# One transformer layer on eight cores: exponentials as stationary operand, h1 and the down projection token-major, finer first loads and later constants

## The chip, the cores and the metric

The kernel runs on the 8 cores of one Trainium2 chip. Each core computes its own 1024 query tokens and exchanges nothing with the others. The metric is the device time of the slowest core in microseconds (us), as a median over executions. An execution of the kernel before takes 2266.26 us (median of 3).

Each core has a matrix engine (TensorE, PE in the profile; its weight loads are PEld), a vector engine (VectorE, DVE), a scalar engine for activation functions (ScalarE, ACT), a general one (GpSimd, POOL) and SyncE (SP), which here only issues DMAs. Matmuls read SBUF and write PSUM, which has 8 banks of 512 fp32 columns.

## The reference

One layer: attention with 16 query heads in 4 key-value groups, a layer norm, a gated feed-forward net with Hadamard transforms (`fwht`) around its weights, and a second layer norm.

```python
q = jnp.einsum('bse,hed->bhsd', x, Wq) + bq      # B=2, S=4096, E=2048, H=16, D=128
k, v = ...                                        # G=4 groups, repeated 4 times
scores = where(causal, -inf, q k^T / sqrt(D));  attn = softmax(scores)
x = _layernorm(x + attn @ v)                      # h1
x_ = fwht(x * SU_ug) / 64                         # over 2048
x_ = silu(x_ @ W_gate.T * s_g) * (x_ @ W_up.T * s_u)   # 8192 wide
x_ = fwht(x_ * SU_dp) / 64                        # over 8192
x = _layernorm(x + x_ @ W_down.T * s_d)
```

## The kernel before, in words

Core c of a batch takes every fourth token from c on, 1024 tokens in two halves `hf` of 512. Everything is feature-major: a tile has 128 features on the partitions and tokens along the free axis. Matmuls are bf16 with fp32 sums. All of them are written through the helper `mm` (L168). The program is written by hand, each engine's queue in program order; `p.inc` gives a token of a semaphore, `p.w` makes an engine wait for it.

1. **Keys and values.** For 8 blocks of 512 tokens, 4 matmul groups for K and 4 for V, each of 16 matmuls 128x512. The first loads of x, Wk and Wv come in quarters (L209), from fp32 in DRAM to bf16 in SBUF on POOL's queue. `evac_k` (ACT, L250) and `evac_v` (DVE, L255) move the sums to SBUF. Ahead of all this the vector engine makes the constants (L225 to L242): it waits for `cst` and then for `cw`, the small matrices, which are queued behind x blocks 1 and 2 on POOL's queue (L222).
2. **Attention.** A head has 8 steps in half 0 and 16 in half 1, 24 in all; a step is two key tiles. `emit_S` makes scores (keys stationary) in two of four banks, ACT takes the exponential of both at once (L416), DVE masks the diagonal (L421). Three steps later `emit_O` multiplies V (stationary) with the exponentials (moving), four steps later `emit_D` a matrix of ones with the same exponentials, which puts the denominators on all 128 partitions. Only the columns from `cs` on are computed, 64 fewer for each diagonal step. Between them `run_items` puts the query projection of a later head (32 matmuls a head, one bank, 7) and the first Hadamard stage `f1` (one a half). At the end of a half ACT makes the reciprocal by Ln and Exp (L454, L456), DVE multiplies, adds x and casts (`half_out`: L463, L466, L470), POOL adds up sums and squares for the layer norm (L473 to L479), and h1 goes to DRAM. Heads 14 and 15 run as (14,0), (15,0), (14,1), (15,1).
3. **Up and gate.** 64 feature blocks times two halves, each 32 matmuls and one Hadamard matmul (`stage1`), whose output goes through DMA to its place in `bt` (L677).
4. **Down.** `second` (L768) is the second Hadamard stage, 64 matmuls and copies a half, DVE and ACT in turn; `down_mm` has the weight as stationary and 512 tokens of `bt` as moving operand. 16 feature blocks times 2 halves, each 64 matmuls. `down_out` adds the normed h1, stores to DRAM, and POOL gathers sums and squares (L815 to L824).
5. **End.** `norm2` sums over the partitions by fp32 matmuls with ones, makes scale and shift rows (128x512), and `final` applies them with two operations per tile, on DVE and every third on POOL (L879, L881), and stores. Half 0 is normed while the last down blocks of half 1 run; half 1 after them.

Of the kernel before, what the change touches and what calls it, by code (L numbers as in the profile page):

```python
# [10 lines left out]
F32 = mybir.dt.float32  # L11
# [6 lines left out]
T = 1024  # L18
# [3 lines left out]
NBLK = S // 512  # L22
CEXP = 30.0
# [32 lines left out]
O_SSQ2 = O_UN + 2 * K1
# [37 lines left out]
def build_nc():  # L94
# [6 lines left out]
    xq = din("xq", [KC, 128, T])  # L101
    WqT = din("WqT", [H, 128, KC * 128])
# [7 lines left out]
    WdownT = din("WdownT", [KC, 128, IC * 128])  # L110
# [4 lines left out]
    ws_dp = din("ws_dp", [128, KC])  # L115
# [4 lines left out]
    out = nc.dram_tensor("out", [KC, 128, T], F32, kind="ExternalOutput")  # L120
    scr_h1 = nc.dram_tensor("scr_h1", [KC, 128, T], F32, kind="Internal")
    scr_h2 = nc.dram_tensor("scr_h2", [KC, 128, T], F32, kind="Internal")

    with ExitStack() as stack:
# [3 lines left out]
        p.sem(*[f"xk{i}" for i in range(3)], *[f"x0{i}" for i in range(4)],  # L128
              *[f"x1{i}" for i in range(4)], *[f"wk{i}" for i in range(4)],
              *[f"wv{i}" for i in range(4)], "wq0", "wq1",  # L130
              *[f"xr{i}" for i in range(3)], *[f"hs{i}" for i in range(3)],
              *[f"f1{i}" for i in range(4)], *[f"ug{i}" for i in range(3)],
              *[f"b1{i}" for i in range(4)], *[f"wd{i}" for i in range(3)],
              "hr0", "hr1", "h2s0", "h2s1", *[f"fa{i}" for i in range(4)],
              *[f"fb{i}" for i in range(4)], *[f"o{i}" for i in range(4)])
# [16 lines left out]
        maskb, h128, st1, st2 = (sb(n, 128, BF16) for n in ("maskb", "h128", "st1", "st2"))  # L152
        ones_f = sb("ones_f", 128)
        a_b = sb("a_b", T)
        bvr = sb("bvr", G * D)
        sumx = sb("sumx", T)
        sqt = sb("sqt", HT)
        bqc, bkc = sb("bqc", H), sb("bkc", G)
        suug, sudp = sb("suug", KC), sb("sudp", IC)
        wsup, wsgt, wsdp = sb("wsup", IC), sb("wsgt", IC), sb("wsdp", KC)  # L160
        scombo, sgate, sdpe = sb("scombo", IC), sb("sgate", IC), sb("sdpe", KC)
# [10 lines left out]
        V = [vb(O_V + t * K1, 512) for t in range(S // 128)]  # L172
        xs = [vb(O_XS + i * 16 * K1, KC * 512) for i in range(3)]
        wk_sb, wv_sb = vb(O_T2, KC * 512), vb(O_T2 + 16 * K1, KC * 512)
        xqb = vb(O_XQ, KC * T)
        wq_sb = [vb(O_WQ + i * 4 * K1, KC * 128) for i in range(2)]
        hsu = [vb(O_HSU + c * 256, 128) for c in range(KC)]
        wm = [vb(O_WM + j * 256, 128) for j in range(KC)]
# [3 lines left out]
        tmp, lnb, rec = vf(O_TMP, HT), vf(O_LN, HT), vf(O_REC, HT)  # L182
        nmb = vb(O_NM, T)
        hb = [vb(O_HB + i * K1, HT) for i in range(2)]
        f1s = [vb(O_F1 + i * K1, HT) for i in range(4)]
        ssq = vf(O_SSQ, T)
        mean_t, var_t = vf(O_WQ, HT), vf(O_WQ + 2 * K1, HT)
# [9 lines left out]
        for dst, src in [(bkc, bk_col), (bvr, bv_row), (bqc, bq_col), (suug, su_ug),  # L197
                         (sudp, su_dp), (wsup, ws_up), (wsgt, ws_gate), (wsdp, ws_dp)]:
            cst = p.inc(sy.dma_start(dst[:, :], src[:, :]), "cst", 16)  # L199


        def piece(dst, src, q, name):
            n = KC * 512 // 4
# [4 lines left out]
        x0, x1, wkt, wvt = [], [], [], []  # L208
        for q in range(4):  # L209
            x0.append(piece(xs[0], xkv[0], q, "x0"))  # L210
            wkt.append(piece(wk_sb, WkT, q, "wk"))
            wvt.append(piece(wv_sb, WvT, q, "wv"))
        for q in range(4):
            x1.append(piece(xs[1], xkv[1], q, "x1"))
# [6 lines left out]
        for dst, src in [(maskb, mask_in), (h128, h128_in), (st1, st1_in), (st2, st2_in)]:  # L221
            cw = p.inc(gp.dma_start(dst[:, :], src[:, :]), "cw", 16)  # L222
# [5 lines left out]
        supad = sumx[:, 0:512].bitcast(BF16)  # L228
        z0 = p.inc(dv.memset(supad, 0.0), "dv")
        p.w(dv, cst)  # L230
        p.inc(dv.tensor_scalar(sgate[:, :], wsgt[:, :], C64R2, None, ALU.mult), "dv")
        t = p.inc(dv.tensor_scalar(scombo[:, :], wsup[:, :], C64R2, None, ALU.mult), "dv")
        p.inc(dv.tensor_scalar(sdpe[:, :], wsdp[:, :], C64R2, None, ALU.mult), "dv")
        p.w(dv, t, z0)
        p.inc(dv.tensor_tensor(scombo[:, :], scombo[:, :], sudp[:, :], ALU.mult), "dv")
        for h in range(8):
            sup_tok = p.inc(dv.tensor_copy(
                supad[:, h * 128 + h * 16: h * 128 + h * 16 + 16], suug[:, :]), "dv")
        p.w(dv, cw)
        for c in range(KC):  # L240
            hsu_tok = p.inc(dv.tensor_scalar(hsu[c], h128[:, :], suug[:, c:c + 1], None,
                                             ALU.mult), "dv")  # L242
# [10 lines left out]
        def evac_v(bk, tok, t_):  # L253
            p.w(dv, cst, tok)
            free[bk] = p.inc(dv.tensor_tensor(V[t_], bank(bk), bvr[:, :], ALU.add), "dv")  # L255
# [747 lines left out]
```

How the kernel before makes its waits and increments, by code:

```python
    def inc(self, inst, name, k=1):  # L78
        inst.then_inc(self.h[name], k)
        self.n[name] += k
        return (name, self.n[name])
# [1 line left out]
    def w(self, eng, *toks):  # L83
        for tok in toks:
            if tok is None:
                continue
            name, v = tok
            if self.met.get((id(eng), name), 0) >= v:
                continue
            self.met[(id(eng), name)] = v
            eng.wait_ge(self.h[name], v)
```

## Time and profile before

| | |
|---|---|
| median of 3 runs | 2266.26 us (2266.21 to 2551.1) |
| the profiled execution | 2265.65 us, its slowest core's span 2264.6 us |
| spans of the cores | 2256.1 to 2264.6 us |
| PE / DVE / ACT / POOL busy | 94% / 25% / 23% / 16% |
| PE matmuls | 10368 |
| start to first exponential | 278.93 us |
| attention | 278.93 to 814.7 us |
| last matmul of the down projection ends | 2217.9 us |

Busy shares are means over stages. PE's busy time overlaps itself: the profile gives a 128x512 matmul 380 ns, while in a dense stretch the next starts 216 ns later. So time is read from starts, and busy shares only tell where an engine idles. The slices of the page are 56.6 us each.

### The profile page before, as it was taken

How to read it: one execution, taken by the hardware profiler on the slowest of the kernel's cores; microseconds unless marked ns; L12 is line 12 of the kernel's file. 1: busy time of each engine (PE TensorE's matmuls, PEld its weight loads, DVE VectorE, ACT ScalarE, POOL GpSimd, SP SyncE). 2: the span in 40 equal slices, each digit the busy share in tenths (PEclk: the TensorE clock that was granted, in tenths of full speed). 3: DMA queues.
4: the chain of work that ended last, by engine and by line, in shares of the span. 5: the costliest groups of instructions: out<-in, count | busy, mean ns of one | idle time of the engine just before them, and what ended most of it. 6: DMA issues, size and time to landing. Idle time of an engine off the chain costs nothing.

```text
span 2264.6 us, 27275 instructions; the slowest of 8 cores (2256.1 to 2264.6 us)
## 1 busy us (share of the span) xinstructions
PE 2128.4 (94%) x10368; PEld 989.7 (44%) x10368; DVE 569.9 (25%) x972; ACT 519.9 (23%) x689; POOL 367.7 (16%) x397
## 2 busy tenths in 40 slices
PE   6699989899999899999999999999999999999992
PEld 2244444445444444444444444444444444444441
DVE  0110123233333452221222222222213611111127
ACT  0000166666767730000000000000002500000000
POOL 2000021222222210000000000000000022333334
PEclk9799999999999999999999999999999999999996
DMA  9576111222221306444544544444546355555445
GB/s 158 93 118 106 37 40 49 61 59 54 61 58 54 80 19 112 93 93 93 93 92 92 92 92 93 91 92 92 91 92 112 79 116 117 117 115 118 112 121 186
DMA packets 79439, 206.25 MB, mean 91 GB/s; under 512 B 11600, under 2 KB 32080, under 8 KB 76496
## 3 DMA queue, kind: packets, MB, share of 16 engines
q0 software_dynamic: 28848, 134.36, 33.5%
q1 hardware_dynamic: 50464, 70.15, 10.5%
q8 instruction: 86, 1.41, 0.2%
q14 instruction: 41, 0.34, 0.1%
HBM read 293.46 MB, written 24.38 MB: 140 GB/s over the span
## 4 chain that ended last, share of the span: by engine, by line
PE 85%; DVE 5%; ACT 3%; issue 2%; another core or an unknown queue 2%; DMA 2%; SPq 0%; DVEq 0%; POOL 0%; ACTq 0%; POOLq 0%
PE PS L168 85%; ACT AR L416 2%; DMA wsdp<-ws_dp 1%; DVE AR L879 1%; DVE AR L421 1%; DVE AR L881 1%; DMA AR<-AR 1%; DVE AR L343 1%; DVE AR L496 0%; ACT AR L454 0%; DVE AR L466 0%; DVE AR L463 0%; DVE AR L538 0%; SPq L199 0%
## 5 line engine op out<-in xcount | busy, mean ns | idle before, releaser
L168 PE MATMUL PS<-AR 128*128 128x512 bf16 (+4 forms) x9280 | 2023.9, 370 | 83.3 <-DVE AR L255 22.7
L168 PEld LDWEIGHTS PS<-AR 128*128 128x128 bf16 x9280 | 894.7, 98 | 1120.1 <-issue 126.7
L416 ACT ACTIVATE AR<-PS,negc 128x1024 bf16<-128x1024 f32 (+7 forms) x384 | 325.4, 863 | 185.3 <-PE PS L168 182.6
L712 ACT ACTIVATE AR<-PS,sgate 128x512 bf16<-128x512 f32 x128 | 88.0, 687 | 816.9 <-PE PS L168 816.9
L716 DVE SCALAR_TENSOR_TENSOR AR<-PS,scombo,AR 128x512 bf16<-128x512 f32 x128 | 96.1, 750 | 448.0 <-ACT AR L712 448.0
L168 PE MATMUL PS<-AR,ones_b 128*128 128x512 bf16 (+7 forms) x768 | 180.7, 317 | 3.0 <-ACT AR L454 1.8
L586 POOL DMA_DIRECT2D AR<-WupT x64 | 34.0, 531 | 812.8 <-PE PS L168 812.8
L672 DVE CAST AR<-PS 128x512 bf16<-128x512 f32 x128 | 88.5, 691 | 270.1 <-PE PS L168 270.1
L421 DVE TENSOR_TENSOR AR<-AR,maskb 128x128 bf16<-128x128 bf16 x256 | 84.7, 335 | 237.0 <-ACT AR L416 236.8
L796 DVE SCALAR_TENSOR_TENSOR AR<-PS,sdpe,AR 128x512 f32<-128x512 f32 x32 | 24.0, 750 | 328.2 <-PE PS L168 327.8
L473 POOL TENSOR_TENSOR sumx<-sumx,AR 128x512 f32<-128x512 f32 x32 | 48.0, 1500 | 338.2 <-DVE AR L466 338.2
L810 ACT ACTIVATE AR<-AR 128x512 f32<-128x512 f32 x2 | 1.3, 629 | 420.2 <-DVE AR L796 388.3
L168 PEld LDWEIGHTS PS<-AR,ones_b 128*128 128x128 bf16 x768 | 69.2, 98 | 60.4 <-issue 16.1
L168 PE MATMUL PS<-AR,st 128*128 128x512 bf16 x160 | 60.7, 386 | 6.7 <-DVE AR L538 3.5
L819 POOL TENSOR_TENSOR sumx<-sumx,AR 128x512 f32<-128x512 f32 x28 | 39.9, 1425 | 160.1 <-DVE AR L796 159.8
L250 ACT ACTIVATE AR<-PS,bkc 128x512 bf16<-128x512 f32 x32 | 21.7, 688 | 189.4 <-PE PS L168 189.3
L255 DVE TENSOR_TENSOR AR<-PS,bvr 128x512 bf16<-128x512 f32 x32 | 21.8, 690 | 169.5 <-PE PS L168 169.5
L168 PE MATMUL PS<-AR,h 128*128 128x512 bf16 x128 | 48.5, 379 | 1.8 <-DVE AR L716 1.8
L774 DVE CAST AR<-PS 128x512 bf16<-128x512 f32 x64 | 44.1, 691 | 13.5 <-PE PS L168 13.5
L777 ACT CAST AR<-PS 128x512 bf16<-128x512 f32 x64 | 37.4, 586 | 24.3 <-PE PS L168 24.3
L479 POOL TENSOR_TENSOR AR<-AR,sqt 128x512 f32<-128x512 f32 x32 | 40.4, 1264 | 5.2 <-POOL sqt L477 0.9
L824 POOL TENSOR_TENSOR AR<-AR 128x512 f32<-128x512 f32 x28 | 36.4, 1300 | 4.0
(72 smaller groups left out, 495.0 us busy)
## 6 DMA issues: line engine op xcount, KB each, us to landing
AR<-WupT POOLq DMA_DIRECT2D x64, 512.0 KB, 5.2
AR<-WgateT POOLq DMA_DIRECT2D x64, 512.0 KB, 8.8
AR<-WdownT POOLq DMA_DIRECT2D x16, 2048.0 KB, 15.3
AR<-AR SPq DMA_DIRECT2D x256, 64.0 KB, 4.9
scr_h<-AR SPq DMA_DIRECT2D x61, 256.0 KB, 3.1
AR<-scr_h SPq DMA_DIRECT2D x61, 256.0 KB, 8.1
AR<-xkv POOLq DMA_DIRECT2D x6, 2048.0 KB, 22.2
AR<-WqT POOLq DMA_DIRECT2D x16, 512.0 KB, 5.8
```

Of the source, the lines that this page charges most:

```text
L168: return pe.matmul(o, lhsT, rhs, start=start, stop=stop, skip_group_check=True)
L416: et = p.inc(ac.activation(ebuf[:, :, cs:], sps[:, :, cs:], AF.Exp, bias=negc[:, 0:1], scale=INV_SQRT_D), "ac")
L421: mt = p.inc(dv.tensor_tensor(ebuf[:, :, cs:cs + 64], ebuf[:, :, cs:cs + 64], mask2, ALU.mult), "dv")
L473: ssum[0][hf] = p.inc(gp.tensor_tensor(sumx[:, hf * HT:(hf + 1) * HT], sumx[:, hf * HT:(hf + 1) * HT], sl, ALU.add), "pl")
L479: ssum[1][hf] = sq_tok[0] = p.inc(gp.tensor_tensor(ssq[:, hf * HT:(hf + 1) * HT], ssq[:, hf * HT:(hf + 1) * HT], sqt[:, :], ALU.add), "pl")
L672: free[bk] = t_ = p.inc(dv.tensor_copy(b1[s_], bank(bk)), "dv")
L712: at = p.inc(ac.activation(gsl[k], bank(2 + k), AF.Silu, bias=0.0, scale=sgate[:, c:c + 1]), "ac")
L716: t_ = p.inc(dv.scalar_tensor_tensor(av[k], bank(k), scombo[:, c:c + 1], gsl[k], ALU.mult, ALU.mult), "dv")
L774: ps_free[bk] = p.inc(dv.tensor_copy(bts(hf, j), bank(4 + bk)), "dv")
L777: ps_free[bk] = p.inc(ac.copy(bts(hf, j), bank(4 + bk)), "ac")
L819: acc_tok[0][hf] = p.inc(gp.tensor_tensor(sum2[:, cols], sum2[:, cols], dst, ALU.add), "pl")
L824: acc_tok[1][hf] = p.inc(gp.tensor_tensor(ssq2[:, cols], ssq2[:, cols], sq2, ALU.add), "pl")
```

## The change

- **Attention output.** The exponentials become the stationary operand, 128 tokens of one key tile at a time, and V with a column of ones beside each group's 128 columns (`VW` = 130 apart) is the moving one, 129 columns. The result has tokens on the partitions and the denominator in column 128. `emit_D` goes. Token tiles wholly ahead of the keys are left out; where a tile is half ahead, a memset zeroes 64 columns of the exponentials. The four token tiles of a half share two banks; the score banks stay, and items now take banks 6 and 7 in turn.
- **End of a half.** `out_bank`, once a bank: reciprocal of 128x2, two fused multiply-adds with x (token-major `xtok`), a cast, `bn_stats`. Then 4 matmuls with the identity transpose h1 for `f1`. ACT's Ln and Exp of 128x512 and all of POOL's sums go.
- **First norm.** `bn_aggr` gives mean and variance per token as columns; diagonal matrices and two fp32 matmuls with ones spread them to rows for the feature-major Hadamard stage.
- **Down projection.** `bt` tiles of 128 tokens are stationary and the weight moves: feature chunks of 256, 512, 512, 512, 256. Weights come in 32 pieces of 1 MB in six places. In chunk 0 both `second` streams run beside it, half 1 sixteen feature steps behind half 0. The last chunk goes token tile by token tile, each normed and stored when it is done.
- **Start.** x block 0, Wk and Wv in eighths; constants made on DVE after block 2; the 16-column matmuls after block 4.

```diff
-        for q in range(4):
-            x0.append(piece(xs[0], xkv[0], q, "x0"))
+        for q in range(8):
+            x0.append(piece(xs[0], xkv[0], q, 8, "x0"))
...
-        p.w(dv, cw)
-        for c in range(KC):
-            hsu_tok = p.inc(dv.tensor_scalar(hsu[c], h128[:, :], suug[:, c:c + 1], None,
+        def small_constants():
...
             if b == 2:
+                small_constants()
...
+        def emit_mask(i):
+            n, h, hf, P, r, cs, first, last = steps[i]
+            if r < 0:
+                return
+            ebuf = eb[i % 6].rearrange("p (k q) -> p k q", k=2)
+            if r % 2:
+                p.w(dv, kv_done, o_tok[i - 6] if i >= 6 else None)
+                p.inc(dv.memset(ebuf[:, :, cs - 64:cs], 0.0), "dv")
...
         def emit_O(i):
-            for k2 in range(2):
-                kt = 2 * P + k2
-                inst = mm(bank(ob, cs), V[kt][:, (h // 4) * 128:(h // 4 + 1) * 128],
-                          eb[i % 6][:, k2 * 512 + cs:(k2 + 1) * 512],
-                          first and k2 == 0, last and k2 == 1)
+            for q in range(max(r, 0) // 2, 4):
+                if first and q % 2 == 0:
+                    p.w(pe, o_free[q // 2])
+                for k2 in range(2):
+                    kt = 2 * P + k2
+                    g = h // 4
+                    inst = mm(PS[:, 2048 + o_off[q]: 2048 + o_off[q] + D + 1],
+                              eb[i % 6][:, k2 * 512 + q * 128: k2 * 512 + (q + 1) * 128],
+                              V[kt][:, g * VW: g * VW + D + 1],
+                              first and k2 == 0 and q % 2 == 0, r == 2 * q + 1 and k2 == 1)
-        def emit_D(i):
-            for k2 in range(2):
-                inst = mm(bank(6, cs), ones_b[:, :], eb[i % 6][:, k2 * 512 + cs:(k2 + 1) * 512],
-                          first and k2 == 0, last and k2 == 1)
...
+        def out_bank(n, h, hf, ob, tok):
+            p.w(dv, tok, rcp_free[ob])
+            t_ = p.inc(dv.reciprocal(...
+            for a, q in enumerate(qs):
+                h1t = p.inc(dv.scalar_tensor_tensor(
+                    sl, ops[:, a, 0:D], rcp[:, 2 * ob + a: 2 * ob + a + 1], sl, ALU.mult,
+                    ALU.add), "dv")
+            o_free[ob] = rcp_free[ob] = h1t
...
-                run_items(i, 0.75 + 1.25 * (512 - cs) / 512)
+                run_items(i, 1.15 + 0.55 * (512 - steps[i][5]) / 512)
...
+        LAG2, SKEW = 3, 16
+        for c in range(4):
+            lag = LAG2 if c == 0 else 0
+            for i in range(IC + SKEW + lag):
+                if c == 0:
+                    for hf in range(2):
+                        if 0 <= i - SKEW * hf < IC:
+                            ev[hf][i - SKEW * hf] = second(hf, i - SKEW * hf)
+                for g in range(2):
+                    f = i - lag - SKEW * g
+                    if 0 <= f < IC:
+                        group(c, g, f)
...
+        def final(t, tok):
+            F = fb[t]
+            h2t = h2_make(NT * 4 + t, F[:, W3:E], tok)
+            s_ = h2_stats(t, 4, F[:, W3:E], h2t)
...
+            lo = p.inc(ac.activation(F[:, 0:896], F[:, 0:896], AF.Identity,
+                                     bias=nmr2[:, t:t + 1], scale=r2[:, t:t + 1]), "ac")
+            hi = p.inc(dv.tensor_scalar(F[:, 896:E], F[:, 896:E], r2[:, t:t + 1],
+                                        nmr2[:, t:t + 1], ALU.mult, ALU.add), "dv")
...
+        for t in range(NT):
+            for f in range(IC):
+                inst = down_mm(4, t, f)
+            tok = p.inc(inst, "pe")
+            final(t, tok)
```

PE's queue in full-width steps of half 1, before. The pairs that wait for `ac` are scores, `ones_b` marks the denominators, the others are outputs and query projection:

```order
L168 MATMUL PS<-AR 128x512 [waits ac]
L168 MATMUL PS<-AR 128x512 x3
L168 MATMUL PS<-AR,ones_b 128x512 x2
L168 MATMUL PS<-AR 128x512 x2
L168 MATMUL PS<-AR 128x512 [waits ac]
L168 MATMUL PS<-AR 128x512 x3
```

The same steps in the changed kernel, and then the turn of a half, where the fifth output matmul of its first step waits for DVE:

```order
L179 MATMUL PS<-AR 128x129 x8
L179 MATMUL PS<-AR 128x512 x2
L179 MATMUL PS<-AR 128x512 [waits ac]
L179 MATMUL PS<-AR 128x512
...
L179 MATMUL PS<-AR 128x512 [waits ac]
L179 MATMUL PS<-AR 128x512
L179 MATMUL PS<-AR 128x129 x4
L179 MATMUL PS<-AR 128x129 [waits dv]
L179 MATMUL PS<-AR 128x129 x3
```

Two outputs and two denominators of 512 columns have become eight of 129.

DVE's queue at the end of a half, before (L463 to L470 are the output, L496 the copy of `f1`):

```order
L421 TENSOR_TENSOR AR<-AR,maskb 128x2x64 [waits ac] x11
L463 TENSOR_TENSOR AR<-PS,AR 128x512 [waits pe]
L466 TENSOR_TENSOR AR<-AR 128x512 [waits dv]
L470 CAST AR<-AR 128x512 [waits dv]
L421 TENSOR_TENSOR AR<-AR,maskb 128x2x64 [waits ac] x2
L496 CAST AR<-PS 128x512 [waits pe,f13]
```

and in the changed kernel (L447 the zeroing, L449 the mask, L513 and L523 copies of the transpose and of `f1`, L472 to L490 `out_bank`):

```order
L447 MEMSET AR 128x2x64
L449 TENSOR_TENSOR AR<-AR,maskb 128x2x64 [waits ac]
L513 CAST AR<-PS 128x512 [waits pe]
L472 RECIPROCAL rcp<-PS 128x2 [waits pe]
L479 SCALAR_TENSOR_TENSOR AR<-PS,rcp,AR 128x128 [waits dv]
L479 SCALAR_TENSOR_TENSOR AR<-PS,rcp,AR 128x128
L485 CAST AR<-AR 128x512 [waits dv]
L490 BN_STATS stat<-AR 128x6 x2
L449 TENSOR_TENSOR AR<-AR,maskb 128x2x64 [waits ac]
L369 TENSOR_SCALAR AR<-PS,bqc 128x512 [waits pe]
```

More and shorter instructions stand between two masks.

PE's queue where the down projection starts, before (`st` is the second Hadamard stage, `b10` and `b11` its input of half 0, `wd0` the weights):

```order
L168 MATMUL PS<-AR,h 128x512 [waits dv]
L168 MATMUL PS<-AR,st 128x512 [waits wd0,b10,b11]
L168 MATMUL PS<-AR,st 128x512 [waits dv]
L168 MATMUL PS<-AR,st 128x512 x2
L168 MATMUL PS<-AR 128x512 [waits dv]
```

and in the changed kernel, there and sixteen steps on:

```order
L179 MATMUL PS<-AR,h 128x512 [waits dv]
L179 MATMUL PS<-AR,st 128x512 [waits b10,b11]
L179 MATMUL PS<-AR,st 128x512 [waits dv]
L179 MATMUL PS<-AR,st 128x512 x2
L179 MATMUL PS<-AR 128x256 [waits dv,wd0]
...
L179 MATMUL PS<-AR,st 128x512
L179 MATMUL PS<-AR,st 128x512 [waits b12,b13,ac]
L179 MATMUL PS<-AR 128x256 x4
```

The wait for half 1's input (`b12`, `b13`) now stands behind 17 Hadamard matmuls and 13 groups of four 256-column matmuls instead of behind all of half 0.

## Rows read from the trace of the kernel before

**Rows 1.** The page: busy tenths of 40 slices, and PE's granted clock.

```profile
PE   6699989899999899999999999999999999999992
ACT  0000166666767730000000000000002500000000
PEclk9799999999999999999999999999999999999996
```

**Rows 2.** Waits, whole span: engine line <- releaser: us in total, times, longest.

```profile
PE PS L168 <- DVE AR L255: 23.6, 2, 22.7
PE PS L168 <- DMA AR<-WkT: 19.6, 4, 14.8
PE PS L168 <- DVE AR L343: 18.2, 15, 2.9
DVE AR L241 <- DMA st<-st_in: 42.8, 1, 42.8
```

**Rows 3.** Busy us by stretch: PE, PEld, DVE, ACT, POOL, then clock, DMA share, GB/s.

```profile
60.00:70.00 10.00, 0.00 (x0) 0.00 (x0) 0.00 (x0) 0.00 (x0) 0.00 (x0) 0.50 1.03 164
80.00:90.00 10.00, 10.00 (x44) 4.29 (x43) 0.00 (x0) 0.00 (x0) 0.00 (x0) 0.90 0.17 34
...
278.93:745.83 466.90, 433.13 (x2512) 222.83 (x2513) 158.87 (x364) 313.36 (x391) 114.74 (x103) 0.99 0.22 55
587.00:618.76 31.76, 30.25 (x180) 15.62 (x178) 11.60 (x26) 22.37 (x28) 8.12 (x7) 1.00 0.24 58
```

**Rows 4.** First quarter of x block 1, issued at 8.0 us: time to landing.

```profile
DMA to landing us min/median/max: 43.3/43.3/43.3
```

**Rows 5.** Exponentials (L416) alone by stretch: busy us and count, clock, DMA share, GB/s.

```profile
587.00:618.76 31.76, 20.32 (x24) 1.00 0.24 58
745.83:814.70 68.87, 39.88 (x48) 1.00 0.29 64
```

**Rows 6.** PE in order of time: start us, us, count; a pair of 128 columns, the end.

```profile
557.47 0.28 PE L168 MATMUL PS<-AR,ones_b 128*128 128x128 bf16 x2
557.58 0.59 PE L168 MATMUL PS<-AR 128*128 128x512 bf16 x2
...
2215.75 2.11 PE L168 MATMUL PS<-AR 128*128 128x512 bf16 x9
```

**Rows 7.** Groups by form: busy us, mean ns of one | idle before, releasers.

```profile
L168 PEld LDWEIGHTS PS<-AR 128*128 128x128 bf16 x9280 | 894.7, 98 | 1120.1 <-issue 126.7
L168 PE MATMUL PS<-AR,ones_b 128*128 128x512 bf16 x320 | 95.1, 379 | 3.0 <-ACT AR L454 1.8
L416 ACT ACTIVATE AR<-PS,negc 128x1024 bf16<-128x1024 f32 x160 | 176.1, 1113 | 109.8 <-PE PS L168 108.0
L421 DVE TENSOR_TENSOR AR<-AR,maskb 128x128 bf16<-128x128 bf16 x256 | 84.7, 335 | 237.0 <-ACT AR L416 236.8
L496 DVE CAST AR<-PS 128x512 bf16<-128x512 f32 x32 | 22.1, 690 | 14.3 <-PE PS L168 14.1
L241 DVE TENSOR_SCALAR AR<-h,suug 128x128 bf16<-128x128 bf16 x16 | 2.7, 249 | 42.8 <-DMA st<-st_in 42.8
```

**Rows 8.** Scatter of `bt` (L677), the last two before the down projection: landing.

```profile
DMA to landing us min/median/max: 13.5/16.4/19.3
```

**Rows 9.** DMA issues, whole span: KB each, median us to landing.

```profile
AR<-AR SPq DMA_DIRECT2D x256, 64.0 KB, 4.9
AR<-scr_h SPq DMA_DIRECT2D x61, 256.0 KB, 8.1
out<-AR SPq DMA_DIRECT2D x32, 256.0 KB, 2.9
```

**Rows 10.** In order of time around the start of the down projection, PE.

```profile
1741.59 1.87 PE L168 MATMUL PS<-AR,st 128*128 128x512 bf16 x4 [2.43 <-DMA AR<-AR]
```

**Rows 11.** In order of time at the end: start us, us, engine, line.

```profile
2226.93 2.04 PE L168 MATMUL PS<-sumx,ones_f 128*128 128x512 f32 x2 [9.07 <-POOL sumx L819]
...
2236.53 0.69 DVE L879 TENSOR_TENSOR AR<-AR 128x512 f32<-128x512 f32 x1
...
2260.99 0.69 DVE L881 TENSOR_TENSOR AR<-AR 128x512 f32<-128x512 f32 x1
```

More of the change, by code:

```diff
@@ L308, in build_nc @@
                     "xq", 16)
[L309 to L311 removed]
+            if b == 4:
+                p.w(pe, made["sup"], cw, free[7])
                 for h in range(8):
@@ L621, in build_nc @@
             if i < NS:
-                cs = steps[i][4]
-                run_items(i, 0.75 + 1.25 * (512 - cs) / 512)
-        while items or state["cur"]:
+                run_items(i, 1.15 + 0.55 * (512 - steps[i][5]) / 512)
+            if i >= LO:
+                n, h, hf, P, r, cs, first, last = steps[i - LO]
+                if r in (3, 7):
+                    out_bank(n, h, hf, r // 4, o_tok[i - LO])
+                if last:
+                    end_half(i - LO)
+            if i < NS:
+                emit_mask(i)
+        while items or fast or state["cur"]:
             run_items(10 ** 9, 4.0)
-        for k in sorted(due):
-            for fn in due.pop(k):
-                fn()
+        assert not due
         att_pe = ("pe", p.n["pe"])
@@ L917, in build_nc, with wd_part, acc_of @@
-        norm2(1, res)
-        for m in (KC - 1, KC - 2, *range(KC - 2)):
-            final(1, m)
-        p.w(sy, *[(f"o{i}", p.n[f"o{i}"]) for i in range(4)])
+                acc_free[bk] = p.inc(ac.copy(bts(hf, j), bank(bk)), "ac")
+            return acc_free[bk]
+        def wd_part(c, f):
+            w = CH_W[c]
+            k = CH_P[c] + f * w // 4096
+            lo = f * w % 4096
+            return k, wd[k][:, lo:lo + w]
+        def acc_of(c, t):
+            if c == 0:
+                return t // 2, 256 * (t % 2)
+            if c == 4:
+                return 4 + t % 4, 0
+            return (t + 4) % 8, 0
@@ new lines, in down_mm, with h2_stats @@
+        def down_mm(c, t, f):
+            bk, lo = acc_of(c, t)
+            k, wpart = wd_part(c, f)
+            p.w(pe, wd_tok[k])
+            if f == 0:
+                p.w(pe, acc_free[bk])
+            return mm(bank(bk, lo, lo + CH_W[c]), bts(t // 4, f, (t % 4) * 128,
+                                                      (t % 4 + 1) * 128), wpart,
+                      f == 0 and lo == 0, f == IC - 1)
+        st_pieces = 8
+        def h2_stats(t, c, tile, tok):
+            p.w(dv, tok)
+            for i in range(CH_W[c] // 256):
+                o_ = (t * st_pieces + CH_E[c] // 256 + i) * 6
+                t_ = p.inc(dv.bn_stats(stat[:, o_:o_ + 6], tile[:, i * 256:(i + 1) * 256]), "dv")
+            return t_
```

753 lines of the change are left out of this document (365 added, 388 removed).

## The prediction

> **What bounds the kernel now.** I read the page's slices first, then the waits, then attention and the end by stretch. The slices show PE at nine tenths nearly everywhere, dips only in the first two and the last [rows 1], so the change pays where it takes columns from PE and where PE stands still. The waits name the one long standstill, 22.7 us behind `evac_v` (L255), and behind DVE itself a DMA: L241 waits 42.8 us for the small matrices [rows 2]. In attention PE works 433 of 467 us while ACT's exponentials take 20.3 of a head's 31.76 us [rows 3, 5]: PE bounds, ACT is second. The last matmul ends at 2217.9 us (2215.75 + 2.11) [rows 6], the span at 2264.6: 46.7 us of tail.
>
> The unit of the sum is the spacing of matmuls. Nine of 512 columns take 2.11 us of which the last is 0.38, so (2.11 - 0.38) / 8 = 0.216 us each, 0.422 ns a column. Two of 128 columns start at 557.47 and the next matmul at 557.58, 0.055 us each [rows 6]. So short matmuls, at least two together, cost their columns only.
>
> **1. Start: -26 us.** Constants are made after block 2, when `cw` has long landed, so `evac_v` of block 0 no longer stands behind it: -22.7. During the standstill the clock fell to half and was back at 80 to 90 us, where 44 matmuls ran instead of 48: about 2 us with the ones before [rows 3]. Eighths instead of quarters let PE end block 0 some 2 us after the last of Wv instead of 3.5, but block 1 needs its first quarter of x, which lands at 8.0 + 43.3 = 51.3 us [rows 4] behind the same bytes; block 0 now ends at 51.9. So they give 0.6 and no more. POOL issues 12 more DMAs, ahead of x block 1, and the transfers are the limit there (share 1.03 [rows 3]): nothing. The 27 small operations moved behind block 2 take 16 x 0.25 + 11 x 0.2 = 6 us of DVE [rows 7]; block 3 first asks for DVE after 4 K groups and a V group, 80 matmuls or 17 us: hidden. Attention begins at 278.9 - 26 = 253.
>
> **2. Heads 0 to 13: -120 us.** A head's columns: scores 17,408 (unchanged), query projection 32 x 512 = 16,384, `f1` 1,024. Before, outputs and denominators take another 17,408 each, in all 69,632 or 29.4 us, of 31.76. After: outputs are 8 a full step, fewer on the diagonal, 40 in half 0 and 104 in half 1, 144 x 129 = 18,576 columns; transposes 8 x 128 = 1,024. In all 54,416 columns or 23.0 us.
> What one output matmul costs is the disputed price. Every one has its own stationary operand. Its bounds from rows: 0.055 us if loads hide as they do for the pair of 128 columns; 0.098 + 0.055 = 0.153 if each load (98 ns [rows 7]) stands in line. I take 0.055: in the pair the load of 98 ns did hide.
> The Trainium skill (TensorE: Matmul & The Clock Gate, "Back-to-back issue gap") says that a sustained stream of load and matmul pairs at 128 columns runs at about 81 ns each. By it the sum would be 2,304 x 0.026 = 60 us higher. The trace has pairs, no runs of eight, so neither is shown for a run.
> On top come waits. Late heads have 2.4 us (31.76 - 29.4), early ones more, 466.9 / 14 = 33.35 on average, mostly PE behind the copy of queries L343, 18.2 us in 15 waits [rows 2]: one bank for all items. Two banks end that. New is the wait for `out_bank`: reciprocal and two multiply-adds stand on DVE between the last output and the fifth output matmul of the next half; with 0.2 to 0.3 us each and as much between them, about 1.2 us against 1.0 us of PE work in between. I take 1.8 us of waits a head, so 24.8. ACT needs 20.3 of it, and loses Ln and Exp, so a full step is 1.23 us of PE (2 x 0.216, 8 x 0.055, 1.7 items) against 1.11 of ACT: PE still ends last, narrowly. DVE has 11.6 us a head now and gets some 5 more, over half full. 466.9 - 14 x 24.8 = 119.7.
>
> **3. Heads 14 and 15: -22 us.** They have no query projection to fill; 68.9 us now. S and O need 2 x 15.2 = 30.4 of PE and norm and Hadamard some 9, while 48 exponentials take 39.9 [rows 5]. ACT ends last; with 7 us for masks, the turn of halves and the last copies, 47.
>
> **4. Up, gate and down: +1 us.** Up and gate are the same matmuls. Down has the same columns: 1,536 matmuls at 0.216 and 1,024 of 256 at 0.108, as 2,048 at 0.216. POOL's sums become `bn_stats` on DVE: hidden, DVE has 13.8 us for four outputs. At its start the last scatters take 13.5 to 19.3 us to land [rows 8] against 4.9 usually [rows 9], since 2 MB of weights run beside them; PE waits 2.4 us for the first [rows 10]. Half 1's input is needed 17 x 0.216 + 13 x 0.432 = 9.3 us after 1741.6, at 1750.9, and at the old times lands at 1740.6 + 19.3 = 1759.9: a wait of 0 to 9 us. Weights now come in rows half as long, which lets the scatters in between sooner; I take 1. DVE waits once for a reload of h1 (8.1 us [rows 9]) with Hadamard copies queued behind it: 3. The waits of 2.4 and 0.9 between half 0 and half 1 go. Sum +1.
>
> **5. Tail: -35 us.** Now POOL's sums, norm matmuls, rows, then 16 tiles [rows 11]. After: only the last token tile: two operations of 256 columns, statistics, Ln, Exp, a column (each 0.2 to 0.4 us, eight with a hop of 0.15 between: 3.5), 1152 columns on DVE 1.3, and 0.5 MB of output, by 2.9 us for 256 KB [rows 9] about 5; with slack 12 instead of 46.7. The reloads of 0.9 MB a tile fit into 7 us a tile if DMA keeps up; if not, 5 more.
>
> Sum: -26 - 120 - 22 + 1 - 35 = -202, from the profiled 2265.65 to 2064 us. The median of the runs, 2266.26, lies 0.6 above that execution, which changes nothing.
>
> **Rivals.**
> *Other engines end last in attention.* ACT at 1.11 of 1.23 us a step and DVE's serial chain at each half leave little slack; PE's queue is strict, so each late mask or `out_bank` is paid by both. For it: waits of 1.2 us (18.2 / 15) are what such a chain costs now. Against: two banks, three steps of lag. One more such wait a half is 32 x 1.25 = 40 us: 2104.
> *Weight loads don't hide fully in runs of eight.* They start no faster than some pace between 0.055 and 0.153; a quarter of the way, 0.080, gives 2064 + 2304 x 0.025 = 2122, half of it, 0.104, 2177. By the Trainium skill's 81 ns (the same page and section) it would be 2124. For it: 98 ns is longer than 55. Against: the pair of rows 6.
> *Slower than before.* The same mechanism at its far end: every output matmul waits for its own load, because the exponentials are written just before and a load cannot be pulled ahead of its wait. At c us each the time is 2064 + 2304 x (c - 0.055); it passes 2266 at c = 0.143. At 0.153 it gives 2290, and beyond 2% slower (2311) from 0.162, where also the matmul's own pipe (380 - 216 = 160 ns beyond its columns [rows 6, 7]) would have to empty each time: 0.098 + 0.215 = 0.313 would be 2658. Against: only the first output of a step follows a wait; the other seven loads are free to run ahead.
> *The change doesn't do what it says at the start.* If something else holds PE at 55 us, 23 us come back: 2087, within my range.
>
> **Numbers.** Forecast 2064, chance 0.57, own range 2040 to 2090 (waits of 0.8 to 3 us a head, tail 10 to 18). Attention bound by ACT and DVE, 2090 to 2115: 0.19. Short weights at 0.07 to 0.09 us, 2100 to 2145: 0.12. Below 2040, if waits nearly vanish: 0.05. Between 2145 and 2221: 0.02. Slower side and what lies near it: 0.05. The range 2038 to 2122 holds about 0.86 by these. 2% of the time is 45 us, about what this kernel's measurement can tell from no change. Faster by more (below 2221): 0.95; within: 0.02; slower: 0.03.
>
> **What would show it.** First exponential near 253 us and no wait above 3 us for L274 (`evac_v`). The pitch from head to head 24 to 26 us, with ACT over 80% busy; runs of eight 129-column matmuls spaced 0.055 us. The last two heads near 47. Output stage from the last matmul to the end under 15. The forecast is wrong if the pitch exceeds 27, which the spacing in the runs of eight would explain (short weights) or not (DVE or ACT), or if down takes over 485 us from its first Hadamard matmul to its last matmul.

## The result, and the profile after

The changed kernel takes 2137.51 us (median of 4 runs, 2135.03 to 2139.06) against 2266.24 beside it, a ratio of 0.9433, interval 0.9415 to 0.9452. It is faster by 129 us where 202 were forecast, and 15 us above the end of the range. Runs in which a die showed a lower clock are left out of ratios. The terms, each between two marks that both traces have (slowest core of each):

| stretch | before | forecast | after | missed by |
|---|---|---|---|---|
| start, to the first exponential | 278.9 | 252.9 | 256.8 | 3.9 |
| heads 0 to 13 | 466.9 | 347.2 | 361.9 | 14.7 |
| heads 14 and 15, up and gate, to the first Hadamard matmul of down | 995.8 | 973.8 | 994.1 | 20.3 |
| down, to the last matmul | 476.3 | 477.3 | 504.5 | 27.2 |
| tail | 46.7 | 12 | 18.1 | 6.1 |

The page of the changed kernel first: busy tenths of 40 slices, PE's clock, the DMA engines' busy share and GB/s.

```profile
PE   6999999999997999999999999999999899898996
ACT  0111277777874110101010101010103300000002
PEclk9999999999998999999999999999999999999998
DMA  9894122222323344444554445445538344646458
GB/s 150 136 147 71 40 68 74 70 72 71 71 61 74 68 89 96 96 94 85 96 97 93 85 97 97 93 84 96 98 69 156 65 87 76 141 79 139 79 147 272
```

Beside [rows 1] PE is full through attention. New are dips of PE in slice 13 (around 660 us) and in the last quarter. The DMA share moves there between 3 and 8 tenths; in the page of before it is 3 to 6.

The waits, as [rows 2]: engine, line, releaser, us in total, times, longest.

```profile
DVE AR L868 <- DMA scr_h<-AR: 37.8, 7, 10.7
...
PE PS L179 <- DMA AR<-WkT: 19.3, 7, 12.0
...
PE PS L179 <- DMA AR<-AR: 13.2, 3, 11.4
...
PE PS L179 <- DVE AR L479: 11.1, 22, 1.1
PE PS L179 <- DVE AR L822: 10.6, 2, 10.2
...
PE PS L179 <- DVE AR L447: 6.5, 11, 1.8
```

The 22.7 us behind `evac_v` are down to 0.9 and the 18.2 behind the copy of queries to 2.7. In their place stand one long wait for a scatter (11.4), the waits for `out_bank` (L479, 11.1 in 22) and for the zeroing of exponentials (L447, 6.5 in 11), and one of 10.2 for the copies of the second Hadamard stage (L822). Behind that one stands DVE, which waits at L868 for stores of h2 to memory.

Stretches of the changed kernel, columns as in [rows 3]: heads 0 to 13, one late head, ten us in the second half of head 14, down, thirty us in it, the tail.

```profile
256.81:618.66 361.85, 341.26 (x3277) 225.03 (x3276) 181.33 (x716) 283.39 (x336) 7.40 (x14) 1.00 0.29 70
568.23:593.55 25.32, 24.29 (x239) 16.14 (x237) 13.43 (x54) 20.24 (x24) 0.53 (x1) 1.00 0.30 74
655.00:665.00 10.00, 5.09 (x29) 3.40 (x30) 2.76 (x10) 1.43 (x3) 0.00 (x0) 0.50 0.26 58
1612.80:2117.30 504.50, 481.75 (x2688) 265.33 (x2688) 120.54 (x218) 47.01 (x81) 13.76 (x26) 0.97 0.53 115
1808.00:1838.00 30.00, 29.02 (x135) 12.97 (x133) 9.87 (x19) 0.00 (x0) 1.59 (x3) 1.00 0.91 179
2117.30:2135.40 18.10, 0.01 (x1) 0.00 (x0) 6.35 (x14) 4.79 (x9) 0.00 (x0) 0.65 0.92 342
```

A head takes 25.8 us on average and 25.32 here; ACT is busy 20.24 of it, as [rows 5] said. In the tail DVE is busy for 6.4 of 18.1 us and ACT for 4.8, while the DMA engines are at 0.92.

The disputed price stands in one row: a run of eight output matmuls, in a window from the start of the first to the end of the last one's turn. The first count is PE.

```profile
605.77:606.16 0.39, 0.39 (x8) 0.39 (x7) 0.00 (x0) 0.13 (x1) 0.00 (x0) 1.00 0.96 293
```

Eight start within 0.39 us: seven spacings of 0.0567 us. Of the 193 runs of eight, 162 show 0.056 to 0.057 throughout; the other 31 have a pause before their fifth matmul, at the turn of a half, and the same spacing on nearly all of the other starts. The loads of 98 ns hide in a long run as in the pair of [rows 6].

### The profile page after: what moved, and what is told of

Its sections match the earlier page's. It is cut to its first block, busy times and chain, and to the rows that moved or that the text cites. A ratio compares the mean times of both kernels' runs of the same rounds, so it can differ in the third digit from the quotient of the medians.

```text
span 2135.4 us, 30182 instructions; the slowest of 8 cores (2124.1 to 2135.4 us)
## 1 busy us (share of the span) xinstructions
PE 2031.7 (95%) x11760; PEld 1045.6 (49%) x11760; DVE 583.2 (27%) x1461; ACT 488.2 (23%) x639; POOL 115.2 (5%) x220
## 4 chain that ended last, share of the span: by engine, by line
PE 83%; DMA 8%; DVE 4%; issue 2%; ACT 2%; POOL 1%; SPq 0%; DVEq 0%; ACTq 0%; POOLq 0%
PE PS L179 83%; DMA scr_h<-AR 3%; DMA AR<-xkv 2%; ACT AR L435 1%; DMA AR<-AR 1%; DMA a_b<-scr_h 1%; DVE AR L479 1%; DMA out<-AR 1%; POOL AR L217 1%; DVE AR L872 0%; DVE AR L868 0%; DVE AR L369 0%; DVE stat L859 0%; DMA AR<-scr_h 0%; DVE rcp L472 0%
## 5 line engine op out<-in xcount | busy, mean ns | idle before, releaser
L179 PE MATMUL PS<-AR 128*128 128x512 bf16 (+3 forms) x11296 | 1988.3, 334 | 63.6 <-DMA AR<-WkT 19.3
L179 PEld LDWEIGHTS PS<-AR 128*128 128x128 bf16 x11296 | 1006.9, 98 | 1021.2 <-issue 115.6
L449 DVE TENSOR_TENSOR AR<-AR,maskb 128x128 bf16<-128x128 bf16 x256 | 51.7, 202 | 109.7 <-ACT AR L435 109.6
L274 DVE TENSOR_TENSOR AR<-PS,AR 128x512 bf16<-128x512 f32 x32 | 21.9, 691 | 217.7 <-PE PS L179 217.7
L868 DVE TENSOR_TENSOR AR<-PS,AR 128x512 f32<-128x512 f32 (+1 forms) x30 | 16.8, 559 | 209.6 <-PE PS L179 164.1
L822 DVE CAST AR<-PS 128x512 bf16<-128x512 f32 x64 | 44.1, 691 | 41.1 <-PE PS L179 41.1
L740 POOL DMA_DIRECT2D AR<-WdownP x32 | 16.9, 531 | 463.4 <-PE PS L179 463.4
L479 DVE SCALAR_TENSOR_TENSOR AR<-PS,rcp,AR 128x128 f32<-128x128 f32 x128 | 39.0, 346 | 8.3 <-DVE rcp L472 3.3
L369 DVE TENSOR_SCALAR AR<-PS,bqc 128x512 bf16<-128x512 f32 x32 | 24.0, 750 | 47.9 <-PE PS L179 47.9
L632 POOL DMA_DIRECT2D AR<-WgateT x64 | 34.3, 536 | 3.4 <-issue 3.2
L868 DVE TENSOR_TENSOR a_b<-PS,AR 128x512 f32<-128x512 f32 (+1 forms) x10 | 6.3, 626 | 100.5 <-PE PS L179 83.1
L490 DVE BATCH_NORM_STATS2 stat<-AR 128x6 f32<-128x128 f32 x128 | 30.9, 284 | 3.3
## 6 DMA issues: line engine op xcount, KB each, us to landing
scr_h<-AR SPq DMA_DIRECT2D x48, 256.0 KB, 3.0
```

Of the source, the lines that this page charges most:

```text
L179: return pe.matmul(o, lhsT, rhs, start=start, stop=stop, skip_group_check=True)
L449: e_tok[i][1] = p.inc(dv.tensor_tensor(ebuf[:, :, cs:cs + 64], ebuf[:, :, cs:cs + 64], mask2, ALU.mult), "dv")
L479: h1t = p.inc(dv.scalar_tensor_tensor(sl, ops[:, a, 0:D], rcp[:, 2 * ob + a: 2 * ob + a + 1], sl, ALU.mult, ALU.add), "dv")
L490: h1_half[n] = p.inc(dv.bn_stats(stat[:, o_:o_ + 6], x_[:, q * 128:(q + 1) * 128]), "dv")
L632: ug_tok[c] = p.inc(gp.dma_start(wgt[c % 3], WgateT[c][:, :]), f"ug{c % 3}", 16)
L822: acc_free[bk] = p.inc(dv.tensor_copy(bts(hf, j), bank(bk)), "dv")
```

## The experiments

Each ratio is against the kernel before in the same job; the changed kernel itself stands at 0.9433.

**Weights of up and gate after the last scatter.** The 11.4 us wait falls in the second half of head 14 (heads 14 and 15 run as (14,0), (15,0), (14,1), (15,1)). In order of time, changed kernel (SPq issues the scatter of `f1`):

```profile
644.68 0.60 SPq L525 DMA_DIRECT2D AR<-AR  x1
...
659.91 0.59 PE L179 MATMUL PS<-AR,st 128*128 128x512 bf16 x1 [11.40 <-DMA AR<-AR]
```

This is the last scatter of half 0 (the 30th of 32). It took 15 us to arrive instead of 5, behind 3 MB of weights. Their issues, first the changed kernel's (the three of `WgateT` lie between them), then those of before with the same scatter, its 30th:

```profile
L631 POOL DMA_DIRECT2D AR<-WupT x3: 531/551/568, 634.4 to 636.5; - x3
```

```profile
L586 POOL DMA_DIRECT2D AR<-WupT x3: 548/568/592, 740.1 to 742.3; - x3
...
774.69 0.61 SPq L498 DMA_DIRECT2D AR<-AR  x1
```

Before, the scatter came 32 us after the last of these issues; now it comes 8.2 us after. In both kernels the weights need up to 20 us to land:

```profile
DMA to landing us min/median/max: 10.2/16.4/20.5
```

(that is `WgateT` in the changed kernel; before, the longest took 20.0). So before, all weights had landed 12 us ahead of the scatter; now it has 13 us of them in front of it. What moved is mostly the issue of the weights. It hangs on the last query projection and came 5.7 us before the first exponential of head 14 (740.15 and 745.83); now it comes 15.7 us after it (634.38 and 618.66), while the scatter went from 28.9 us after it to 26.0. The quota of `run_items` fell from 2.0 to 1.7 in a full-width step, which makes the projections finish later; that this alone did it was not tried. PE also asks sooner: 3.8 us after the scatter's issue (648.5) instead of 8.2 (782.9).

```diff
+            if (h, hf) == (H - 1, 0):
+                p.w(gp, f1_tok[0], f1_tok[1])
+                for c in range(3):
+                    ug_load(c)
...
-            if hf == 1 and h == H - 1:
-                for c in range(3):
-                    ug_load(c)
```

> The changed kernel with the first three pairs of up and gate weights (3 MB) loaded only when the last f1 of half 0 has landed. Theory (the stall of 11.6 us before the first Hadamard matmul of half 0 is a scatter that shares the DMA engines with those 3 MB): the stall shrinks to under 2 us, the clock does not fall there, and the kernel takes 2137 - 13 = about 2124 us. Rival (the last two heads are bound by ACT, and the stall only takes up slack that comes back elsewhere): within 3 us of 2137.

Measured: 2124.75 us, ratio 0.9375 (0.9359 to 0.9391), 13 us less. The wait is gone and with it the half clock, in the same ten us and over both heads:

```profile
617.10:669.00 51.90, 47.62 (x455) 31.58 (x459) 38.63 (x131) 40.07 (x50) 3.17 (x6) 1.00 0.49 91
655.00:665.00 10.00, 9.89 (x101) 6.89 (x102) 5.92 (x14) 8.01 (x8) 0.00 (x0) 1.00 1.04 170
```

The theory holds: of the 20.3 us missed there 12 to 13 are this one collision.

**Four buffers for h1 and h2 in down.** The other long wait, in order of time in the changed kernel (L868 writes h2 into one of three buffers, L885 stores it):

```profile
1691.15 0.43 SPq L885 DMA_DIRECT2D scr_h<-AR  x1
...
1694.17 0.53 SPq L885 DMA_DIRECT2D scr_h<-a_b  x1
1700.49 0.42 DVE L868 TENSOR_TENSOR AR<-PS,AR 128x256 f32<-128x256 f32 x1 [6.23 <-DMA scr_h<-AR]
...
1702.02 1.27 DVE L822 CAST AR<-PS 128x512 bf16<-128x512 f32 x2
...
1702.84 1.01 PE L179 MATMUL PS<-AR 128*128 128x256 bf16 x4 [10.22 <-DVE AR L822]
```

DVE's fourth tile wants the buffer of the first, whose store (issued at 1691.15) took 9.2 us to land; the copies of half 1 stand behind it in DVE's queue, and PE behind the copies.

```diff
+        wmf = wmt[:, :].bitcast(F32)
+        hr.append(wmf[:, 0:HT])
+        h2.append(wmf[:, HT:T])
...
-        hr_tok, hr_free, h2_free = [None] * len(outs), [None] * 3, [[], [], []]
+        hr_tok, hr_free, h2_free = [None] * len(outs), [None] * 4, [[] for _ in range(4)]
...
```

> The changed kernel with four instead of three buffers each for reloaded h1 and for the h2 that is stored, in the down projection. Theory A (DVE stands behind stores that land late, one buffer short of a group of four outputs): the three gaps of 2.2 us at the start of each of the two later 512 chunks go, and most of the 10.4 us gap in chunk 0: 2137 - 18 = 2119. Theory B (the queue of stores and reloads itself is too slow beside weights, so a fourth buffer only moves the wait): under 8 us gained.

Measured: 2123.89 us, 0.9368 (0.9352 to 0.9385), 13.6 us less. The wait for L822's copies fell from 10.2 to 3.9 us, the later ones were shortened from 11.3 us to 7.6 in all: stores still land late, the slowest now after 26.3 us. Right in kind, less than expected.

**The copies on ACT.** Another way round the same block: the last sixteen copies of half 1 all go to ACT.

```diff
-            if n2[0] % 2:
+            if n2[0] % 2 and not (hf == 1 and j >= IC - SKEW):
```

> The changed kernel with the last 16 Hadamard copies of half 1 (chunk 0 of down) all on ACT instead of every other one on DVE. Theory (the 10.4 us gap is PE behind copies that are queued on DVE behind an output that waits for a store to land): the gap goes, 2137 - 10 = 2127. Rival (PE then waits for the same output's bank or weights): under 3 us gained.

Measured: 2121.27, 2124.01, 2185.98 and 2491.71 us, from which no ratio was taken. The two lowest are 14 to 16 us under 2137.5. In the profiled one (2121.27) PE no longer waits for any copy in the first chunk, and the waits for L868 of the later chunks stay at 6.9 us in 4. So the 10 us need both, a late store and copies behind it in DVE's queue; what the edit is worth is not settled.

**Weight rows of 4 KB.** Why do stores take so long? One theory: a store waits its turn behind long packets of weights, and half as long rows would halve that.

```diff
-            wd_tok[k] = p.inc(gp.dma_start(wd[k], WdownP[k][:, :]), f"wd{k % 6}", 16)
+            for s_ in range(2):
+                cs_ = slice(s_ * 2048, (s_ + 1) * 2048)
+                wd_tok[k] = p.inc(gp.dma_start(wd[k][:, cs_], WdownP[k][:, cs_]),
+                                  f"wd{k % 6}", 16)
```

> The changed kernel with each 1 MB piece of down weights loaded as two transfers of half its columns, so that a row in SBUF is 4 KB instead of 8 KB; same bytes. Theory (a store's packets take turns with weight packets, so their landing goes with the time of one weight packet, 0.62 us): stores land in about half the 22 us, the gaps at chunk starts (12.7 us together) go: about 2124 us. Rival (the DMA engines' total rate is what is short): landings and gaps as they are, 2137.

Measured: 2131.87 us, 0.9409 (0.9391 to 0.9428), an interval that overlaps that of the changed kernel. First the stores between 1800 and 1850 us in the changed kernel, then stores and reloads here (its stores alone: median 10.2, longest 23.8):

```profile
DMA to landing us min/median/max: 3.3/8.3/24.5
```

```profile
DMA to landing us min/median/max: 3.0/10.0/23.8
```

The wait for the copies was 12.3 us instead of 10.2. The theory falls: with rows half as long the stores land as late as before.

**Stores first.** The rival: the DMA engines carry more than they can while three pieces, stores and reloads are due together (0.91 of their time and 179 GB/s in the row 1808 to 1838), and whoever is issued late waits for all of it. Then a piece held back lets the stores through, whatever its rows.

```diff
-                    wd_load(k + 6)
+                    wd_load(k + 6, *[(f"h2s{i}", p.n[f"h2s{i}"]) for i in range(3)])
```

> The changed kernel where POOL asks for the next piece of down weights only when the stores of h2 issued so far have landed (three buffers as before). Theory (three pieces of 1 MB come within 14 us at the end of a chunk, together with 8 reloads and stores, and fill the engines for 30 us; six pieces in store give the weights time): the stores land in under 6 us, the gaps of 12.7 us at the starts of chunks 2 and 3 and of 10.4 us in chunk 0 go, new waits for weights stay under 3 us: 2137 - 20 = 2117. Rival (the weights are then late, and PE waits for pieces instead): no gain, with waits of PE on the weights in the trace.

Measured: 2125.93 us, 0.9396 (0.9357 to 0.9435). Stores and reloads between 1800 and 1850 us (the stores alone have the same median and longest), and what PE waits for in down:

```profile
DMA to landing us min/median/max: 4.0/4.7/15.8
```

```profile
PE PS L179 <- DMA AR<-WdownP: 5.3, 1, 5.3
PE PS L179 <- DVE AR L822: 4.3, 2, 3.9
PE PS L179 <- DVE AR L868: 3.0, 1, 3.0
```

Most stores land in about 5 us, the copies' wait falls from 10.2 to 3.9, and a wait for weights, 5.3 us, is the price (3.6 to 4.7 on cores 0, 1, 2 and 7). Some 12 of the 20 us came back. The ratio's interval still overlaps that of the changed kernel (0.9415 to 0.9452), so the gain by itself is not clear of noise; the landing times are, and the same edit on top of four buffers, below, is. That the stores land late because loads are issued close before them is shown by that; why they can't pass the loads is not.

**The first output of a half in two parts.** PE waits 11.1 us for L479. Here the first two outputs of a half come first, then the Hadamard and query items, then those that need the second bank.

```diff
+            f_ = i >= LO and steps[i - LO][6]
             if i >= LO:
-                emit_O(i - LO)
+                emit_O(i - LO, 0, 2 if f_ else 4)
...
                 run_items(i, 1.15 + 0.55 * (512 - steps[i][5]) / 512)
+            if f_:
+                emit_O(i - LO, 2, 4)
```

> The changed kernel where the output matmuls of the first step of a half are split: token tiles 0 and 1, then the other work of that step, then tiles 2 and 3, which wait for the bank of the half before. Theory (12.1 us of attention is PE waiting 0.6 us for that bank at most half ends): some 0.4 us of other work covers each of about 28 waits, 8 to 10 us gained, 2128. Rival (DVE's chain and ACT are close behind, the wait comes back one step later): under 3 us.

Measured: 2130.65 us, 0.9401 (0.9384 to 0.9417), 7 less; the wait for L479 (here L480) in attention:

```profile
PE PS L179 <- DVE AR L480: 4.1, 11, 1.1
```

Heads 0 to 13 take 354.5 us instead of 361.9, most late heads 24.9. The sum had 24.8 for the changed kernel, which did not have this edit.

**The constants alone, on the kernel before.**

```diff
             if b == 2:
+                small_constants()
...
-            if b == 3:
+            if b == 4:
```

> The kernel before with one part of the change alone: the small constants made after block 2 and the 16-column matmuls after block 4; loads in quarters as before. Theory (the standstill of 22.7 us and the half clock after it go, nothing else): 2266 - 25 = 2241. Rival (the time comes back as a wait for x block 1 or in attention): over 2250.

Measured: ratio 0.9896 (0.9875 to 0.9917), 24 us. Attention began at 256.0 us with quarters; the changed kernel's eighths gave 256.8, in one execution each. The eighths bring nothing that shows here.

**No denominators, on the kernel before.** The old layout with 103 us of columns less, but one bank for all items.

```diff
-            for k2 in range(2):
+            for k2 in range(2) if first else (1,):
+                if not (first or last):
+                    d_tok[i] = ("pe", p.n["pe"])
+                    return
```

> The kernel before with the matmuls with ones left out in all steps of a half but the first and the last, so the denominators are wrong; everything else stays. It takes 243,712 columns or 103 us off PE in attention. Theory (attention was bound by PE with short waits, so most of it shows, but ACT with 22.4 us a head and the one bank of items hold the pitch at 26 or more): 2266 - 85 = 2181. Rival (PE's columns alone count): 2163. Rival (waits of half ends and query copies grow as the cover goes): over 2200.

Measured: 2221.0 us, 0.9797 (0.9779 to 0.9814): 45 of the 103. PE's waits in it:

```profile
PE PS L168 <- DVE AR L343: 27.0, 23, 3.9
...
PE PS L168 <- DVE AR L421: 17.6, 17, 1.2
PE PS L168 <- DVE AR L499: 13.1, 17, 2.2
```

Before, L343, the copy of queries, cost 18.2 us, the masks (L421) 2.5 and the copy of `f1` (L496 there) 10.8. So 26 of the missing 58 us are more of these waits: columns taken from PE turn into waits behind the copies out of the one item bank, and behind the masks. The granted clock of attention is 0.97 here against 0.99. How the other 32 us divide is not resolved.

**One item bank in the changed kernel.**

```diff
-                    state["cur"] = [line.popleft(), 0, 6 + state["n"] % 2]
+                    state["cur"] = [line.popleft(), 0, 7]
```

> The changed kernel with one part undone: items (query projection, transposes, f1, first Hadamard matmuls) all use bank 7, as before the change. Theory (what the denominators' matmuls leave free turns into time because two banks take PE off the copies of the item before; without that the kernel before lost its columns to waits): each query copy and each transpose costs PE about 1 us again, the pitch of heads goes from 25.8 to 28 to 30 us: 2137 + 45 = about 2180. Rival (DVE's shorter chain at half ends is what does it): under 2150.

Measured: 2220.62 us, 0.9794 (0.9777 to 0.9811), 83 more where 45 were expected. Heads 0 to 13, one of the slower ones and one at full clock:

```profile
256.42:694.34 437.92, 367.51 (x3277) 236.44 (x3278) 183.81 (x716) 284.16 (x336) 7.41 (x14) 0.95 0.24 58
...
344.75:378.90 34.15, 27.87 (x239) 17.91 (x237) 13.77 (x55) 20.45 (x24) 0.53 (x1) 0.90 0.24 59
...
604.13:634.24 30.11, 25.02 (x238) 16.23 (x236) 13.19 (x52) 20.18 (x24) 0.53 (x1) 1.00 0.26 62
```

PE stands idle for 70.4 us instead of 20.6, and the same 3277 matmuls keep it busy 26 us longer. A head at full clock is busy 0.7 us longer (25.02 against 24.29), 10 in 14 heads; the other 16 go with the granted clock of 0.95. The theory named the copies of items (L369, L513, L523); they hold PE for 20 us of the pauses, and zeroing and masks (L447, L449) for 35. So with the changed kernel's other parts in place, 83 of the 129 us hang on the second item bank, which `emit_D` had to free first.

**All four together**: the edits of the scatter, the four buffers, the copies on ACT and the split output.

> The changed kernel with up and gate weights late (e1), four buffers (e2), copies on ACT (e4) and the split first output (e6). If the four causes are separate, their gains add: 2137.5 - 12.8 - 13.6 - 4 (what e2 leaves of the chunk 0 gap) - 6.9 = 2100. If one returns elsewhere (DMA in the last chunk, above all), over 2106.

Measured: 2099.85 us, 0.9264 (0.9241 to 0.9286). The gains add: 12.8, 13.6 and 6.9 taken from 2137.5 give 2104, and 2100 with the 4 expected of the copies. Then two additions, each on top. Stores first, over four buffers:

```diff
-                    wd_load(k + 6)
+                    wd_load(k + 6, *[(f"h2s{i}", p.n[f"h2s{i}"]) for i in range(4)])
```

> e10 with stores ahead of weights as in e5. Theory (at chunk starts some 8 us of waits are left, they are stores beside bunched weights): 3 to 6 us below e10, less up to 4 of waits for the last pieces, which e5 showed. Rival (those waits eat it): equal to e10 within 2 us.

Measured: **2086.73 us**, 0.9206 (0.9188 to 0.9224), the best version: 8% below the kernel before, 51 us below the changed one. Its fastest core is no faster than without the edit (2081.8 and 2082.5 us), but the slowest comes down from 2095.9 to 2085.5. Its down and its tail:

```profile
1593.40:2072.90 479.50, 472.25 (x2644) 264.06 (x2685) 118.54 (x218) 54.75 (x94) 13.75 (x26) 0.99 0.55 127
2072.90:2085.50 12.60, 0.00 (x0) 0.00 (x0) 2.74 (x6) 1.63 (x3) 0.00 (x0) 0.62 0.82 264
```

Down at 479.5 and a tail of 12.6, near the 477.3 and 12 that were forecast. The tail of the version without this edit is 16.7 on its slowest core; why holding weights back shortens the tail too was not tried. And, on the version without it, the last two fetches of 0.9 MB issued only when tile 3 was normed:

```diff
-                    fetch(q)
+                fetch(4)
+                fetch(5)
             final(t, tok)
+            if t == 3:
+                fetch(6)
+                fetch(7)
```

> e10 with the last two of the four reloads of 0.9 MB that follow token tile 3 asked for only after tile 3 is normed. Theory (from tile 3 on DMA moves 339 GB/s, and the small reload of h1 that the last tiles need stands behind 3.7 MB of h2): 2 to 4 us less tail than e10. Rival (the bytes are the limit, whatever their order): same within 1.5 us.

Measured: 0.9264 (0.924 to 0.9288), the ratio of the version it was added to. Asking for the last two fetches later brings nothing.

## Why the prediction was wrong

The start and heads 0 to 13, where most of the gain was to come, gave 127 of 146 us. Heads 14 and 15 gave nothing, down got longer, and the tail is 6 us over: three terms, and in each of them a transfer was late that the sum had at no cost or at its usual landing.

- **Start**, forecast -26, came -22. The stall behind `evac_v` went as said; L274 now holds PE for 0.9 us. Block 1 waits for its first quarter of x, as foreseen, but until 54.5 us:

```profile
54.51 5.77 PE L179 MATMUL PS<-AR 128*128 128x512 bf16 x26 [1.19 <-DMA AR<-xkv]
```

  The sum had taken the landing of before, 51.3. What made it 3 us later was not tried.
- **Heads 0 to 13**, forecast -120, came -105. The price of an output matmul, 0.055, was right (0.057). By the Trainium skill (TensorE: Matmul & The Clock Gate, "Back-to-back issue gap") it would have been about 81 ns in a sustained stream; here runs are eight long with 512-column matmuls between them, and in 162 of 193 runs of eight the spacing is 56 to 57, with a pause inside the others. The 2,304 matmuls cost 2304 x 0.0017 = 4 us more than counted. The other 11 are time beyond the columns, 2.6 us a head instead of 1.8, which was the mis-sized term. The largest part is the turn of a half: by the starts of matmuls, 31 of 32 halves pause before their fifth output, 0.2 to 1.7 us each and 18 in all, 13.5 of them in heads 0 to 13. The sum had 0.2 a half; it was 0.5. Not in the sum at all was the zeroing (L447), 6.3 us in 10 waits there. The rival on DVE's chain at each half named this mechanism, but put 1.25 us on each of 32 halves; the split output took 7 us back. The prediction also read too much into L343 for the kernel before: its 18.2 us were the longest entry, but a third of the 55 us that 14 heads took beyond their columns.
- **Heads 14 and 15**, forecast -22: came -2, up and gate counted in. Here the step failed: the sum counted ACT's exponentials, masks and copies, and no transfer. The weights of up and gate, issued 21 us later than before as seen from head 14, met the last scatter of half 0, and PE waited 11.4 us for it and then worked at half the clock (0.50 from 655 to 665 us). Without the collision the two heads take 51.9 us, 5 over the forecast.
- **Down**, forecast +1, came +28. The step that failed is "DVE waits once for a reload of h1", 3 us: the stores of h2 were missing from the sum. A buffer is free only when its store has landed, there are three, and the sum took a median landing of [rows 9] for a stretch where three pieces of weights, stores and reloads are issued together. The longest store took 24.5 us where those medians are 2.9 to 8.1. In the first chunk the skew puts half 1's copies behind h2's stages in DVE's queue, so that a late store became 10.2 us of PE; in later chunks PE waited 11.3 us for banks that DVE had not emptied. In all PE stood idle for 22.8 of the 504.5 us, and was busy 6.6 longer than before, in part at a lowered clock (0.69 from 1700 to 1710 us). The term for half 1's scatter, 1 us, was near (1.8 measured), but the reason given for it, that shorter rows let scatters in sooner, was not borne out: rows halved once more let no store in sooner. The forecast's own test, 485 us, named the place.
- **Tail**, forecast 12, came 18.1. The chain of small operations was about right; the rest is the DMA engines, at 342 GB/s, which after the last matmul still have two fetches, two reloads and the outputs to move. The last reload of h1 but one, issued at 2103.8 behind four fetches, landed after 18.5 us; the tile before the last waited for it, and the last stood behind that one:

```profile
2122.38 0.48 DVE L872 SCALAR_TENSOR_TENSOR AR<-a_b,a_col,AR 128x256 f32<-128x256 f32 x1 [2.94 <-DMA a_b<-scr_h]
```

  The sentence "if not, 5 more" named this case; it should have been the forecast.

The misses sum to 72 us: some 45 are transfers that landed late (27 in down, 12 in heads 14 and 15, 6 in the tail), 15 the heads. The interval 2100 to 2145 had a chance of 0.12, but for short weights that take 0.07 to 0.09 us each, which did not happen; no rival of the forecast was a collision of transfers, which did.

## What to carry to other kernels

When PE's work is rearranged, transfers that are issued by position in the program move against each other: for each issue, find the place of the work that it hangs on in the new order, and ask what else is in flight at the landing. A median landing says nothing about a stretch where software-queue casts of 1 MB are issued in threes; take there the bytes due over the rate seen. And a store whose buffer a strict queue waits for is on the critical path of everything behind it: give it a fourth buffer, or hold the weights back until it has landed.

## What the runs showed of the hardware

- Transfers of SP's queue that mostly land in 3 to 5 us took up to 15 us (a scatter) and 24 to 26 us (the slowest 256 KB stores) when issued beside 3 MB of loads of POOL's queue. The DMA engines were busy for 0.91 of the time there and moved 179 GB/s (1808 to 1838 us); they moved 342 GB/s in the tail, where no such load ran. Halving the row of the loads left the longest landing at 23.8 us. The Trainium skill (DMA: Bandwidth & Descriptors, "Queues, rings and completion order") says that an engine takes the queues in turn, a packet each. From that alone one would expect a store to pass a load soon; in these rows it doesn't, and no run here shows why.
- PE's granted clock falls under many short pauses, not only in a long stall. With 70 us of pauses in 438 it was 0.95; with 21 in 362 it was 1.00. One head with 6.3 us of pauses had 0.90, another with 5.1 had 1.00. In the one item bank kernel this cost some 16 us beside the pauses themselves. The Trainium skill (TensorE: Matmul & The Clock Gate, "A second HAM failure mode: psum-queue depth-cycling") describes such a swing of the clock for another kernel, in which PE idles briefly between groups of matmuls; it gives no size.
- The mask on DVE (L449) takes 202 ns on average where it took 335 in [rows 7]; POOL then made the sums of the norm in attention (114.7 us busy) and now is nearly idle there (7.4). That the two are linked was not tried.
